# Coupling of the two adapters moved from the R rows into the U table of a four-layer residual kernel

### What does this kernel compute?

```python
x = x + einsum('bct,bcd->bdt', x, w0[subject]) + bias[subject][:, :, None]            # 8 matrices 64x64
x = x + x @ W_base.T + sc1[e] * ((((x @ Wt.T) @ A1[e].T) @ Bw[e].T) @ Wp.T)           # 4 adapters e, rank 16
x = x + einsum('bct,bcd->bdt', x, w2[condition])                                      # 200 matrices 64x64
x = x + x @ W3.T + sc3[a] * ((x @ A3[a].T) @ Bm[a].T)                                 # 8 adapters a, rank 16
```

### What was edited?

The product of layer 1's output factor Q_e with layer 3's input factor A_a, which before made R depend on both adapters (32 combinations x 16 rows), is put into U: U's second half becomes (I+W_base) A_a + P_e (Q_e A_a). R then holds only Q_e (I+W3) and the scaled B_a, 192 rows per half instead of 640. TensorE forms P transposed and turns it, then makes four U products; VectorE adds to each its A_a part; ScalarE and VectorE write U's high and low halves straight into the table while splitting. The condition matrices are gathered once, behind the load of w3t. The R tables are stored ahead of the condition matrices, and GpSimd's bias sums stand behind its first four R gathers, six chunks there and two inside the loop (before: five ahead of the gathers, two behind them, one in the loop). The diff is cut to its core.

```diff
-    r_table = nc.dram_tensor("r_table", [2 * (R1_ROWS + Q3_ROWS), T], f32).ap()
+    r_table = nc.dram_tensor("r_table", [2 * RANKS, T], f32).ap()
...
+        pt_sb = sb("pt_sb", [E1 * RK, T])
+        qa_sb = sb("qa_sb", [E1 * RK, E1, E3 * RK])
         qat_sb = sb("qat_sb", [E1 * RK, E3 * RK])
-        pg = sb("pg", [128, 2, KT, RANKS], f32r)
+        p_hl = sb("p_hl", [128, 2, KT, E1 * RK], f32r)
...
-        r_hi, r_lo = r_all[:, 0:GP, :], r_all[:, GP:2 * GP, :]
+        u_f = s_sb
+        qn_hi, qn_lo = g_all[0:E1 * RK, 0, 0, :], g_all[0:E1 * RK, 0, 1, :]
...
-            r_part1 = r_table[0:2 * R1_ROWS, :].rearrange("(h c p) n -> h c p n", h=2, p=128)
-            q3_part2 = r_table[2 * R1_ROWS:, :].rearrange("(h p) n -> h p n", h=2)
-
-            def store_r_table(hl, ready, r_part, q3_part):
-                sp.wait_ge(ready, 5)
-                sp.dma_start(r_part1[hl].rearrange("c p n -> p c n"), r_part.bitcast(f32)).then_inc(table_stored, 16)
-                sp.dma_start(q3_part2[hl], q3_part.bitcast(f32)).then_inc(table_stored, 16)
+            def store_r_table(hl, ready, qn_part, q3_part):
+                sp.wait_ge(ready, 2)
+                sp.dma_start(r_table[RANKS * hl:RANKS * hl + E1 * RK, :], qn_part.bitcast(f32)).then_inc(table_stored, 16)
+                sp.dma_start(r_table[RANKS * hl + E1 * RK:RANKS * hl + RANKS, :], q3_part.bitcast(f32)).then_inc(table_stored, 16)
 
             for j in range(GP):
                 fetch_x(j, j)
+            store_r_table(0, r_hi_ready, qn_hi, q3_hi)
+            store_r_table(1, r_lo_ready, qn_lo, q3_lo)
             sp.wait_ge(w2_plus_i, 1)
             sp.dma_start(w2_batch[0:FIRST, :], w2_rows[0:FIRST, :]).then_inc(w2_first_stored, 16)
             sp.wait_ge(w2_first_stored, 16)
             for h in range(2):
                 fetch_w2(h, h)
...
-            sp.wait_ge(w2_plus_i, 2)
...
             pe.wait_ge(loaded["a3t"], 16)
+            pe.wait_ge(q_ready, KT)
+            accumulate(bank[5][:, 0:128], both_q, lambda k: a3t_sb[:, k, :]).then_inc(qat_done, 1)
             pe.wait_ge(loaded["wbase"], 16)
             for m in range(KT):
                 last = accumulate(bank[4][:, cols(m)], lambda k: wbase_sb[:, k, cols(m)], lambda k: a3t_sb[:, k, :])
             last.then_inc(pg_done, 1)
-            pe.wait_ge(q_ready, KT)
-            accumulate(bank[5][:, 0:128], lambda k: a3t_sb[:, k, :], both_q).then_inc(qa_done, 1)
             for k in range(KT):
                 pe.wait_ge(n3_ready, k + 1)
                 last = nc.tensor.matmul(bank[7][:, :], both_q(k), n3_sb[:, k, :], start=(k == 0), stop=(k == KT - 1))
             last.then_inc(qn_done, 1)
-
...
+            pe.wait_ge(loaded["a1t"], 16)
+            pe.wait_ge(loaded["wt"], 16)
+            accumulate(bank[6][0:E1 * RK, :], lambda k: a1t_sb[:, k, :], lambda k: wt_sb[:, k, :]).then_inc(pt_done, 1)
+
+            def n13_product(m):
+                need(pe, u_f_ready, m)
+                accumulate(bank[m][:, :], lambda k: wbase_sb[:, k, cols(m)], lambda k: n3_sb[:, k, :]).then_inc(n13_done, 1)
+
+            pe.wait_ge(n1_ready, 1)
+            n13_product(0)
+            pe.wait_ge(pt_ready, 1)
+            pe.wait_ge(qat_ready, 1)
+            for m in range(KT):
+                last = nc.tensor.matmul(bank[5][:, 128 + 64 * m:192 + 64 * m], pt_sb[:, cols(m)], ident[0:E1 * RK, 0:E1 * RK],
+                                        start=True, stop=True)
+            last.then_inc(pg_done, 1)
             pe.wait_ge(qa_ready, 1)
-            for ac in range(E3 // 2):
-                nc.tensor.matmul(bank[ac][:, :], qa_sb[:, 2 * ac:2 * ac + 2, :].rearrange("p a b -> p (a b)"),
-                                 q3_sb, start=True, stop=True).then_inc(r_done, 1)
-
-            pe.wait_ge(qa_rows_ready, 1)
-            nc.tensor.matmul(bank[5][0:E1 * RK, 128:256], qa_rows[:, :], ident[:, :], start=True, stop=True).then_inc(qat_done, 1)
-            pe.wait_ge(loaded["wt"], 16)
-            pe.wait_ge(loaded["a1t"], 16)
             for m in range(KT):
-                last = accumulate(bank[6][:, 64 * m:64 * m + 64], lambda k: wt_sb[:, k, cols(m)], lambda k: a1t_sb[:, k, :])
-            last.then_inc(pg_done, 1)
-
-            pe.wait_ge(n1_ready, 1)
-
-            def n13_product(m):
-                pe.wait_ge(r_f_ready, m + 1)
-                accumulate(bank[m][:, :], lambda k: wbase_sb[:, k, cols(m)], lambda k: n3_sb[:, k, :]).then_inc(n13_done, 1)
+                nc.tensor.matmul(bank[U_BANK[m]][:, :], pt_sb[:, cols(m)], qa_sb[:, :, :].rearrange("p e c -> p (e c)"),
+                                 start=True, stop=True).then_inc(u_done, 1)
+            pe.wait_ge(pg_f_ready, 2)
+            accumulate(bank[4][:, 0:RANKS], lambda k: ones[:, :], lambda k: pg_f[:, k, :]).then_inc(v_done, 1)
...
-            n13_product(0)
-            n13_product(1)
-            pe.wait_ge(ones_r_ready, 1)
-            pe.wait_ge(pg_ready, 1)
-            pe.wait_ge(qat_ready, 1)
-            accumulate(bank[5][:, 0:2 * RANKS], lambda k: ones_r[:, :], lambda k: pg[:, :, k, :]).then_inc(v_done, 1)
-            n13_product(2)
-            pe.wait_ge(pg_f_ready, 2)
-            channel_products(0, 0, 0)
-            n13_product(3)
+            for m in range(1, KT):
+                n13_product(m)
             pe.wait_ge(pick_e_ready, 1)
-            nc.tensor.matmul(bank[4][:, 0:B], qat_sb[:, :], pick_e[0:64, :], start=True, stop=True).then_inc(picked_done, 1)
+            nc.tensor.matmul(bank[5][:, 0:B], qat_sb[:, :], pick_e[0:64, :], start=True, stop=True).then_inc(picked_done, 1)
             pe.wait_ge(n13_ready, 1)
             z_product(0, 0, 0)
-            channel_products(0, 0, 1)
+            pe.wait_ge(u_f_ready, KT)
+            channel_products(0, 0, 0)
...
             nc.tensor.matmul(bank[7][:, :], pick_a[:, :], q3_sb, start=False, stop=True).then_inc(sum_done, 1)
+            channel_products(0, 0, 1)
...
-            for ac in range(E3 // 2):
-                act.wait_ge(r_f_ready, ac + 1)
-                nc.scalar.copy(r_hi[:, ac, :], r_f[:, ac, :]).then_inc(r_hi_ready, 1)
+            act.wait_ge(qn_ready, 1)
+            nc.scalar.copy(qn_hi, qn_sb[0:E1 * RK, :]).then_inc(r_hi_ready, 1)
             x_high(0, 0, 1)
-            act.wait_ge(pg_f_ready, 2)
-            nc.scalar.copy(pg[:, 0, :, :], pg_f[:, :, :]).then_inc(pg_hi_ready, 1)
+            n13_high(0)
             act.wait_ge(w0_table_ready, 1)
             for j in range(GP):
                 pair_w0(first_subjects[j], 0, j)
-            act.wait_ge(pg_ready, 1)
-            act.wait_ge(r_lo_ready, 5)
-            for hl in range(2):
+            act.wait_ge(pg_f_ready, 2)
+            nc.scalar.copy(p_hl[:, 0, :, :], pg_f[:, :, 0:E1 * RK]).then_inc(p_hi_ready, 1)
+
+            def spread_p(hl):
                 for k in range(KT):
                     nc.scalar.copy(
                         u_table[:, :, k, hl, 0:RK].rearrange("p (a e) r -> p a e r", e=E1),
-                        pg[:, hl, k, 0:E1 * RK].rearrange("p (o e r) -> p o e r", o=1, e=E1).to_broadcast([128, E3, E1, RK])
+                        p_hl[:, hl, k, :].rearrange("p (o e r) -> p o e r", o=1, e=E1).to_broadcast([128, E3, E1, RK])
                     ).then_inc(u_table_ready, 1)
-            n13_high(0)
+
+            act.wait_ge(v_done, 1)
+            act.wait_ge(p_ready, 1)
+            for m in range(KT):
+                act.wait_ge(u_f_ready, m + 1)
+                nc.scalar.copy(u_table[:, :, m, 0, RK:RB].rearrange("p (a e) r -> p e a r", e=E1),
+                               u_f[m][:, :].rearrange("p (e a r) -> p e a r", e=E1, r=RK)).then_inc(u_hi_ready, 1)
+            spread_p(0)
+            spread_p(1)
             w2_high(0, 0)
-            act.wait_ge(u_table_ready, 4 * KT)
+            act.wait_ge(u_table_ready, 3 * KT)
             gather_u(first_combos[0], 0, 0)
             n13_high(1)
...
-            dve.wait_ge(w2_gathered, 16)
-            nc.vector.tensor_scalar(w2_rows[0:FIRST, 0:C * C:C + 1], w2_rows[0:FIRST, 0:C * C:C + 1], 1.0, None, ALU.add
-                                    ).then_inc(w2_plus_i, 1)
+            dve.wait_ge(qat_done, 1)
+            nc.vector.tensor_tensor(
+                qa_sb[:, :, :], bank[5][0:64, 0:128].rearrange("p (o c) -> p o c", o=1).to_broadcast([64, E1, E3 * RK]),
+                own_adapter[0:64, 0:E1].rearrange("p (e o) -> p e o", o=1).to_broadcast([64, E1, E3 * RK]),
+                ALU.mult).then_inc(qa_ready, 1)
+            nc.vector.tensor_copy(qat_sb[:, :], bank[5][0:64, 0:128]).then_inc(qat_ready, 1)
...
-            dve.wait_ge(qa_done, 1)
-            nc.vector.tensor_tensor(
-                qa_sb[:, :, :], bank[5][:, 0:64].rearrange("p (o r) -> p o r", o=1).to_broadcast([128, E3, E1 * RK]),
-                own_adapter[:, :].rearrange("p (a o) -> p a o", o=1).to_broadcast([128, E3, E1 * RK]),
-                ALU.mult).then_inc(qa_ready, 1)
```

(151 more changed lines are left out.)

### Where does the old version spend its time?

How to read it: one execution, slowest core, us unless ns; L and a number is a source line. 1 busy time by engine, 2 the same in 40 slices (tenths; PEclk the granted TensorE clock), 3 DMA queues, 4 the chain that set the end, 5 groups by cost and what they waited for, 6 DMA issues and landing times.

```text
span 362.1 us, 7647 instructions
## 1 busy us (share of the span) xinstructions
PE 340.6 (94%) x1602; PEld 273.5 (76%) x1602; DVE 253.3 (70%) x501; ACT 227.9 (63%) x631; POOL 187.8 (52%) x289
## 2 busy tenths in 40 slices
PE   7779829889999999999999999999999999999995
PEld 7746314668888888888888888888888888888883
DVE  2195995577777777777777777777777777777644
ACT  1013743748777777777767776768676767675640
POOL 1210887385555555555555555556555555555520
PEclk9899968999999999999999999999999999999999
DMA  8969728298988888888888888888889888877542
GB/s 207 324 248 317 287 56 291 84 243 233 278 232 257 244 256 227 267 232 251 234 258 239 248 247 244 244 250 227 270 223 264 229 263 235 257 232 226 163 133 88
DMA packets 54308, 84.27 MB, mean 233 GB/s; under 512 B 22513, under 2 KB 22898, under 8 KB 53634
## 3 DMA queue, kind: packets, MB, share of 16 engines
q1 hardware_dynamic: 48656, 64.51, 60.5%
q0 software_dynamic: 5328, 19.17, 18.1%
q10 hardware_dynamic: 306, 0.39, 0.4%
HBM read 62.30 MB, written 21.76 MB: 232 GB/s over the span
## 4 chain that ended last, share of the span: by engine, by line
PE 80%; DMA 9%; DVE 5%; POOL 2%; issue 2%; ACTq 1%; ACT 1%; SPq 0%; POOLq 0%
PE bank L428 48%; PE bank L390 12%; PE bank L309 10%; DMA w_rows<-w,small_sb 5%; PE bank L433 4%; PE bank L432 4%; DVE u_table L739 2%; PE bank L372 2%; DMA w_batch<-w_rows 2%; DMA small_sb<-small 2%; ACTq L458 1%; DVE x_hl L584 0%; POOL beta_sum L857 0%; DVE pg L584 0%; POOL beta_sum L852 0%
## 5 line engine op out<-in xcount | busy, mean ns | idle before, releaser
L428 PE MATMUL bank<-n,x_hl 128*128 128x512 f32 x768 | 189.4, 395 | 0.0
L428 PEld LDWEIGHTS bank<-n,x_hl 128*128 128x128 f32 x768 | 140.1, 188 | 28.8
L889 POOL TENSOR_TENSOR zs<-zw 128x128 f32<-128x128 f32 x64 | 44.5, 695 | 114.9 <-DVE zw L722 114.8
L732 DVE SCALAR_TENSOR_TENSOR out_sb<-s_sb,beta_cols,bank 128x512 f32<-128x512 f32 x64 | 47.8, 747 | 61.7 <-issue 44.3
L867 POOL DMA_INDIRECT r_sb<-r_table,r_at x64 | 65.7, 1026 | 10.1 <-issue 4.3
L390 PE MATMUL bank<-g_hl,l_hl 128*128 128x512 f32 x192 | 54.5, 392 | 0.8 <-DVE g_hl L584 0.8
L584 DVE TENSOR_TENSOR x_hl<-x_f,x_hl 128x512 fp32r<-128x512 f32 x64 | 51.2, 800 | 2.5 <-ACT x_hl L491 1.2
L474 ACT CAST w_b<-w_table 128x64 fp32r x128 | 24.8, 243 | 43.5 <-issue 42.8
L468 ACT CAST u_sb<-u_table 128x256 fp32r x128 | 45.5, 402 | 5.3 <-DVE u_table L739 5.0
L504 ACT CAST g_hl<-bank 128x512 fp32r<-128x512 f32 x64 | 37.3, 582 | 15.9 <-PE bank L433 15.7
L584 DVE TENSOR_TENSOR g_hl<-bank,g_hl 128x512 fp32r<-128x512 f32 x64 | 43.8, 684 | 2.9 <-ACT g_hl L504 2.9
(11 more groups left out here) (111 smaller groups left out, 302.8 us busy)
## 6 DMA issues: line engine op xcount, KB each, us to landing
x_f<-xt SPq DMA_DIRECT2D x64, 256.0 KB, 3.3
s_sb<-sum_batch SPq DMA_DIRECT2D x128, 128.0 KB, 3.2
out<-out_sb SPq DMA_DIRECT2D x64, 256.0 KB
w_f<-w_batch SPq DMA_DIRECT2D x32, 128.0 KB
r_table<-r_sb SPq DMA_DIRECT2D x2, 1024.0 KB, 7.2
w_batch<-w_rows SPq DMA_DIRECT2D x1, 1792.0 KB, 8.9
u_table<-wpt SPq DMA_DIRECT2D x2, 512.0 KB, 6.1
wbase_sb<-wbase SPq DMA_DIRECT2D x1, 1024.0 KB, 9.2
```

Of the source, the lines that this page charges most:

```text
L428: nc.tensor.matmul(g_ps[even][:, :], x_hl[j][:, k, xp, :], n13[:, k, np_, :], start=(k == 0 and xp == 0 and np_ == 0), stop=False)
L732: nc.vector.scalar_tensor_tensor(out_sb[slot], s_sb[slot][:, :], beta_cols[:, bass.ds(t, 1)], out_ps[even][:, :], ALU.mult, ALU.add).then_ ...
L889: nc.gpsimd.tensor_tensor(zs[even][:, :], zw[even][:, 0:128], zw[even][:, 128:256], ALU.add).then_inc(zs_ready, 1)
```

### How fast was the old version?

| what | value |
|---|---|
| measured time, median of 3 | 362.3 us (361.38 to 363.59) |
| profiled execution: its time / its span | 363.8 us / 362.1 us |
| busy over the span: TensorE / VectorE / ScalarE / GpSimd | 340.6 / 253.3 / 227.9 / 187.8 us |
| TensorE busy in 20 to 40, 40 to 60, 60 to 76 us | 18.13 of 20, 12.51 of 20, 13.16 of 16 us |
| TensorE busy in 76 to 120, 120 to 200, 200 to 280 us | 43.85 of 44, 80.00 of 80, 80.00 of 80 us |
| granted TensorE clock in 20 to 40, 40 to 60, 60 to 76, 76 to 120 us | 1.00, 0.74, 1.00, 1.00 |
| first pair's x N product starts | 64.14 us |
| GpSimd: one later chunk, product and sum | 1.11 + 1.32 us |
| GpSimd: folding and doubling the sums | 1.58 + 0.59 us |
| GpSimd: starts of the first four R gathers | 49.82, 51.14, 52.84, 54.11 us |
| R table stores, high and low halves | 2 x 1024 KB and 2 x 256 KB |

### Did it help?

Change in run time: -1.2%.

The changed kernel takes 358.16 us (median of 4, 357.02 to 359.1) against 362.75 us before (361.38 to 363.59): ratio 0.9876, 95% interval 0.9829 to 0.9923. It is faster, by 4.6 us, and not by the 11 us that were forecast; the time lies above the forecast range. The profiled execution took 358.77 us, its span is 356.5 us (before 362.1).

A forecast was written before the change was run, and what follows sets the result against it. The prediction took GpSimd to bind the set-up and TensorE the pair loop after it. The moment from which TensorE no longer idles goes from 76 to about 65 us; with an unchanged rest, about 351.5 us, range 347 to 357.

The forecast's parts named there:

- the 11 us that were forecast: Set-up: the moment from which TensorE no longer idles moves from 76 to about 65 us, the time to about 351.5.
- The cause of the gain: Set-up: full condition gather, issued only behind the first gather and its store, landed at 36.78 us; one gather replaces both.
- the 32 forecast: Set-up: the one gather starts when w3t is in, near 21 us, takes 11.2 us and lands near 32.
- The set-up up to the pair loop: TensorE: U products 3.6 us, three N products 10.6, done near 47; pair loop entered near 53 instead of about 63.
- One term: VectorE in the set-up: eight spread copies of 8.44 us become four additions and four subtractions, about 5 us.
- The step that failed: GpSimd binds: after six chunks, two more with folding, masks and a gather end near 65 us, ending the set-up.
- the 54 forecast: GpSimd's bias sums: four gathers at about 1.3 us end near 40, six chunks near 54.
- unchanged rest: Pair loop: from the moment TensorE no longer idles, the remaining time stays as before; TensorE busy without a gap.
- The rival to slower: Set-up DMA: table stores land near 49.8 us as now, sums end near 78, giving 364 us; chance of slower 0.02.

### Why the direction was right and the size wrong

**The cause of the gain** was named: the full gather of the condition matrices that waited for the store of a first one. The change took 4.6 us off (ratio 0.9876), and the single gather by itself brings at least all of it. Put alone into the old kernel it gave 356.19 us, ratio 0.9809; with the two-step gather put back into the changed kernel the time was 362.99 us, ratio 1.0007. The gather landed at 27.27 us, earlier than the 32 forecast: it could be issued at 15.85 us, when w3t was in, and not near 21. The prediction left out that VectorE also waited 6.55 us for the first gather; before, that put the additions to w3 at 20.91 us. The single gather takes away this wait too, and no run tells the shares of the two apart.

**The set-up up to the pair loop** came out near the forecast: the products for U took 3.65 us (3.6 forecast), the three remaining N products 10.46 us (10.6), and TensorE entered the loop at 51.15 us (53). One term was too small: VectorE's four additions and four subtractions into U had been put at 5 us together and took 2.9 and 6.4. The subtractions lie on the chain of waits up to the loop. That the entry came early all the same is in part luck: the N products were done at 44.0 us and not near 47, and so two misses partly cancel. The coupling in U, with its small tables and reordered set-up, shows no gain of its own: with the single gather and the old order of the sums the kernel took 355.03 us with it (0.9799) and 356.19 us without it (0.9809).

**The step that failed** is that GpSimd's work binds: "two more with folding, masks and a gather near 65". That step added up GpSimd's work as if nothing interrupted it, to say when TensorE can turn the bias sums (the bias transpose, taken as the end of the set-up). Behind the first pair's mask GpSimd stood idle 7.15 us, until 58.91, waiting for the second pair's z, and the last two chunks of the sums stood behind that wait in its program. The sums were folded at 68.65 instead of 65 us. That the first six chunks were done at 50.55 us, and not at the 54 forecast, gained nothing: the time went into the idle stretch.

This idle stretch was no news. The trace of before has it too, 6.66 us ahead of the same mask at 68.83. What set the transpose in both kernels is a chain that the prediction left out: VectorE finishes the channel sums (l_sb, from TensorE's channel products); ScalarE splits off their high half, copies eight W0 matrices (layer 0's channel matrices) and only then comes to the first pair's z and the second pair's swap; GpSimd masks the second pair, then adds its last chunks and folds the sums. From the end of the channel sums to the transpose the chain took 14.5 us before (61.64 to 76.14) and 17.0 us after (51.73 to 68.71), as the change put a second chunk behind that mask. So the transpose moved by the 9.9 us that the channel sums moved, less 2.5 us for that chunk: 7.4 us, and not 11. With the old order of the sums in the changed kernel the chain was 14.5 us again (51.28 to 65.82), and with the two-step gather 17.0 (58.10 to 75.08).

The same chain explains the wait for the first pair's z, 0.83 us before and 3.90 after. From the channel sums to that z it is 6.1 us in both kernels; but TensorE came to its x N product 13.0 us earlier and the channel sums only 9.9, as the change put their second half behind the products for N's column sums. How early TensorE starts does not decide it: with the two-step gather put back into the changed kernel that product started at 57.51 us, 6.4 us later, and the wait was 3.91 us; with the single gather in the old kernel, where the channel products stand in the old order, it started at 52.64 us and the wait was 2.00 us. That the moved half is the reason is read from the programs and the traces; no run moved it back alone.

Both ends of the chain were tried. With the sums back in the old order, one chunk in the loop instead of two, the kernel took 355.03 us: the new place of the sums costs 0.8%, about 2.8 us. With the last chunks moved into GpSimd's idle stretch it took 355.12 us (0.9750). With the W0 copies moved into an idle stretch of ScalarE the transpose came 2.0 us earlier and the kernel took 356.57 us (0.9795), a gain whose interval overlaps the changed kernel's. With the last chunks and the W0 copies both moved it took 354.68 us, not the 349 to 351 expected of it: VectorE's subtractions then stood between.

**The second miss** is the "unchanged rest". From the third pair's z R product on it is unchanged (282.1 and 282.4 us). But the 2.56 us wait for the sums was followed by a granted clock of 0.51 (1.2 instead of 2.4 GHz), and the third pair's x N product took 4.50 instead of 2.96 us, 1.54 us more. That the clock falls behind idle time agrees with the Trainium skill, "TensorE: Matmul & The Clock Gate", What's actually happening: "the default state is throttled, and activity releases the throttle."

The two account for the size in the profiled executions: 3.7 us at the transpose (68.7 against 65) and 1.5 us of clock make 5.2 us, of the 5.4 by which the span, 5.6 us shorter, fell short of the 11 forecast.

**The rival to slower**, table stores landing as late as before, did not happen: GpSimd's first R gather, which waits for them, started at 29.91 us.

### What carries over to other kernels?

When one wait is taken away, take the point that ends the set-up and follow its chain backwards in the trace of before, through the program order of every engine. Here that chain ran through ScalarE's W0 copies and GpSimd's idle stretch before as well as after, and it moved only as far as its first link, the channel sums, less the work that the change added to it. An engine's work may be summed into a time only where its program has no wait in between. And test a change of several parts part by part: one move carried all the gain of this one, and another took part of it back.

### What did the runs show of the hardware?

VectorE's subtraction of two SBUF operands of 128x512 mostly slowed down beside GpSimd's arithmetic. The four that write U's low halves, by tile, first in the changed kernel, where GpSimd was at its sums from 34.68 us, then with the two-step gather, where it issued gathers until 43.3 us (duration ns least/median/most, first and last start):

```profile
L584 DVE TENSOR_TENSOR u_table<-s_sb,u_table x4: 1526/1647/1851, 34.4 to 39.3; 128x512 fp32r<-128x512 f32 x4
```
```profile
L585 DVE TENSOR_TENSOR u_table<-s_sb,u_table x4: 678/724/1935, 41.1 to 43.0; 128x512 fp32r<-128x512 f32 x4
```

Beside sums each takes 1.5 to 1.9 us; beside gathers the least takes 0.68, and the one of 1.94 fits the start of the sums at 43.36 us. Not every such pair was slowed: in the changed kernel one subtraction of x at 46.24 us took 0.68 us, and the GpSimd sum that began beside it at 46.33 took 1.75 us, where others took 1.27 to 1.60. Subtractions with a PSUM operand (N's low halves) kept 0.68 us throughout. The Trainium skill, "GPSIMD Engine Reference", Specifications, has the SBUF interfaces of the two engines as shared, with contention for VectorE instructions with two SBUF inputs; the trace agrees. So sums on GpSimd were not free here, where VectorE had SBUF pairs to subtract on the path.
